# Cross attention over heads: normalising by a second exponential instead of a reciprocal and a product

**Profiler page.** One profiled execution on the slowest core, in us unless ns is written; L12 is line 12 of the kernel. 1 busy time (PEld: TensorE's weight loads), 2 busy tenths in 40 slices (PEclk: granted clock), 3 DMA queues, 4 the chain that ended last, 5 costly groups with the idle time before them and its releaser, 6 DMA issues.

```text
span 738.6 us, 18064 instructions
## 1 busy us (share of the span) xinstructions
PE 601.4 (81%) x7604; PEld 358.1 (48%) x7604; DVE 544.1 (74%) x820; ACT 334.6 (45%) x468; POOL 444.9 (60%) x307
## 2 busy tenths in 40 slices
PE   5879999999999999999999984436666878464695
PEld 2525656566665656666565422225555656341231
DVE  2757778778777877877771587999999999965432
ACT  3525565555656555565652462122224242425641
POOL 4105766676676667667676006999999999810000
PEclk9759999999999999999999996555566565655589
DMA  8031332332332333223320000000000000000001
GB/s 273 0 86 45 87 76 62 82 85 62 72 87 66 71 81 88 65 67 88 78 54 2 0 1 2 2 0 3 1 2 2 2 2 2 1 2 0 1 14 43
DMA packets 32881, 32.47 MB, mean 44 GB/s; under 512 B 5313, under 2 KB 30754, under 8 KB 32802
## 3 DMA queue, kind: packets, MB, share of 16 engines
q1 hardware_dynamic: 32802, 31.33, 17.0%
HBM read 5.04 MB, written 1.05 MB: 8 GB/s over the span
## 4 chain that ended last, share of the span: by engine, by line
PE 51%; DVE 23%; POOL 14%; issue 6%; ACT 4%; DMA 1%; DVEq 0%; SPq 0%; POOLq 0%; ACTq 0%
PE ps L1032 48%; DVE m_q L780 5%; POOL xn_hi L374 4%; POOL xs L380 4%; POOL xs L376 2%; DVE xm L846 2%; DVE xsum L851 2%; PE ps L1176 2%; DVE r L857 2%; POOL r L384 2%; POOL xn_lo L384 1%; DVE parts L736 1%; DVE xe L736 1%; DVE xrec L853 1%; DMA xT<-in_x 1%
## 5 line engine op out<-in xcount | busy, mean ns | idle before, releaser
L351 POOL TENSOR_TENSOR r<-r 128x1024 f16<-128x1024 f32 x128 | 239.6, 1893 | 136.2 <-ACT r L495 136.2
L780 DVE TENSOR_REDUCE m_q<-ps 128x2 f32<-128x1024 f32 x128 | 156.3, 1221 | 62.1 <-PE ps L1032 62.1
L1032 PE MATMUL ps<-r 96*128 96x64 f16 (+3 forms) x1536 | 171.8, 282 | 18.4 <-ACT xe L565 16.9
L495 ACT ACTIVATE r<-ps 128x1024 f32<-128x1024 f32 x128 | 126.2, 1011 | 67.8 <-PE ps L1032 67.8
L1032 PEld LDWEIGHTS ps<-r 96*128 96x128 f16 (+3 forms) x1536 | 85.9, 115 | 94.9 <-issue 27.2
L1032 PE MATMUL ps<-v_hi,r 128*128 128x65 f16 x2048 | 103.9, 194 | 0.4 <-POOL r L351 0.4
L1032 PEld LDWEIGHTS ps<-v_hi,r 128*128 128x128 bf16 (+1 forms) x2048 | 97.9, 97 | 7.9 <-issue 6.8
L565 ACT ACTIVATE xe<-ps 128x1024 f32<-128x1024 f32 x40 | 40.9, 1023 | 131.6 <-DVE r L857 70.8
L1032 PE MATMUL ps<-v_lo,r 128*128 128x64 f16 x1024 | 99.7, 192 | 0.0
L1032 PEld LDWEIGHTS ps<-v_lo,r 128*128 128x128 bf16 x1024 | 93.5, 98 | 0.2
L374 POOL TENSOR_TENSOR xn_hi<-xe 128x512 f32<-128x512 f32 x40 | 50.5, 1263 | 48.5 <-ACT xe L565 48.4
(11 more groups left out here) (196 smaller groups left out, 1198.3 us busy)
## 6 DMA issues: line engine op xcount, KB each, us to landing
r<-parts SPq DMA_DIRECT2D x96, 128.0 KB, 2.5
r<-xe SPq DMA_DIRECT2D x96, 128.0 KB, 2.4
xT<-in_x SPq DMA_DIRECT2D x4, 256.0 KB, 4.2
r<-m_row SPq DMA_DIRECT2D x64, 1.0 KB
out_T<-xT SPq DMA_DIRECT2D x4, 256.0 KB
r<-in_wq SPq DMA_DIRECT2D x1, 512.0 KB, 6.0
r<-in_wk SPq DMA_DIRECT2D x1, 512.0 KB, 6.8
r<-in_wv SPq DMA_DIRECT2D x1, 512.0 KB, 7.6
```

Of the source, the lines that this page charges most:

```text
L351: pool.tensor_tensor(prob_lo[:, h, tiles, :], prob[:, h, tiles, :], prob_hi[:, h, tiles, :], ALU.subtract).then_inc(lo_pool, 1)
L495: act.activation(prob[:, h, 2 * half:2 * half + 2, :], st[half], ACT.Exp, scale=DH ** -0.5).then_inc(exp_done[half], 1)
L780: dve.tensor_reduce(m_q[:, slot, :, q], ps[:, 5:7, :], AX_X, ALU.max).then_inc(max_done, 1)
L1032: return pe.matmul(o, lhsT, rhs, start=start, stop=stop, skip_group_check=True)
```

**Old kernel.**

| what | before |
|---|---|
| time, median of 3 runs | 738.07 us (735.99 to 738.17) |
| the profiled execution's own time | 740.44 us |
| its span in the trace | 738.6 us |
| mean granted clock of TensorE | 0.825 |
| busy over the span: PE, DVE, POOL, ACT | 601.4, 544.1, 444.9, 334.6 us |
| 0 to 440 us: granted clock | 0.97 |
| 475 to 512 us: granted clock | 0.50 |
| 535 to 660 us: granted clock | 0.61 |

**Task.**

```python
energy = jnp.einsum('bhqd,bhkd->bhqk', Qh, Kh) * scale      # 16 heads of 8, scale 8 ** -0.5
attn = jax.nn.softmax(energy, axis=1)
out = jnp.einsum('bhqk,bhkd->bhqd', attn, Vh)
out = out.transpose(0, 2, 1, 3).reshape(b, -1, D_MODEL)
return out @ Wo_w.T + Wo_b
```

**Modification.** The scale 8 ** -0.5 is folded into the query projection. The first exponential is written with the heads innermost and is only summed, by one VectorE reduction. ScalarE takes the logarithm of the sum twice, once written as f16 and once as f32; GpSimd subtracts the two for the low half. TensorE subtracts both halves from the energies still in PSUM, and a second exponential writes the weights already normalised. GpSimd splits off the low halves of all 16 heads. The energies rotate through three slots instead of two, so the batch work shares one bank. The high and low half of the values lie side by side, so four products of 16 or 8 columns replace six of 8, and VectorE adds the two halves when it takes the tile out of PSUM. A table set that holds both Ln and Exp is loaded at the start.

```diff
-    pool.tensor_tensor(xs8[:, :, :], e[:, 0:8, :], e[:, 8:16, :], ALU.add).then_inc(x_tree, 1)
-    pool.tensor_tensor(xs4[:, :, :], xs8[:, 0:4, :], xs8[:, 4:8, :], ALU.add).then_inc(x_tree, 1)
-    pool.tensor_tensor(xs2[:, slot, :, :], xs4[:, 0:2, :], xs4[:, 2:4, :], ALU.add).then_inc(x_sum, 1)
+    pool.tensor_tensor(xlog_lo[:, w % 2, :], xlog[:, w % 2, :], xlog_hi[:, w % 2, :],
+                       ALU.subtract).then_inc(x_lo, 1)
...
+    for heads in (slice(0, 8), slice(8, 16)):
+        pool.tensor_tensor(lo[:, heads, cols], a[:, heads, cols], hi[:, heads, cols],
+                           ALU.subtract).then_inc(x_low, 1)
...
+            act.preload_act_table_set("natural_log_exp_and_others")
...
+    act.activation(xe[:, w % 2, :, :], slot_of(w).rearrange("p a (h q) -> p q (a h)", q=64), ACT.Exp).then_inc(x_exp, 1)
...
+    act.activation(xlog_hi[:, w % 2, :], xsum[:, w % 2, :], ACT.Ln).then_inc(x_log, 1)
+    act.activation(xlog[:, w % 2, :], xsum[:, w % 2, :], ACT.Ln).then_inc(x_log, 1)
...
+    act.activation(a[:, :, cols], slot_of(w).rearrange("p a (h q) -> p (a h) q", q=64), ACT.Exp).then_inc(x_exp2, 1)
...
+                exp_first(w - 1)
+                exp_second(w - 2)
+                log_sum(w - 1)
...
-    dve.tensor_tensor(xsum[:, :], xs2[:, slot, 0, :], xs2[:, slot, 1, :], ALU.add).then_inc(x_add, 1)
-    dve.reciprocal(xrec[:, slot, :], xsum[:, :]).then_inc(x_rec, 1)
-    dve.tensor_tensor(a[:, :, cols], xe[:, slot, :, :],
-                      xrec[:, slot, :].unsqueeze(1).broadcast_to([128, XH, 64]), ALU.mult).then_inc(x_norm, 1)
-    dve.tensor_tensor(lo[:, 0:8, cols], a[:, 0:8, cols], hi[:, 0:8, cols], ALU.subtract).then_inc(x_lo_d, 1)
+    dve.tensor_reduce(xsum[:, w % 2, :], xe[:, w % 2, :, :], AX_X, ALU.add).then_inc(x_sum, 1)
...
+    dve.tensor_reduce(xo[:, n % KT, :].rearrange("p (h d) -> p h d", h=XH), o.rearrange("p h two d -> p h d two"),
+                      AX_X, ALU.add).then_inc(x_out, 1)
...
+            def shift_log(w):
+                pe.wait_ge(x_exp, w + 1)
+                pe.wait_ge(x_lo, w + 1)
+                for half in range(2):
+                    o = slot_of(w)[:, half, :].rearrange("p (h q) -> p h q", q=64)
+                    for part in (xlog_hi, xlog_lo):
+                        last = mm(o, minus_ident16[:, :], part[:, w % 2, :].unsqueeze(1).broadcast_to([128, 8, 64]),
+                                  False, part is xlog_lo)
+                last.then_inc(x_shift2, 1)
...
-                    mm(o, xa_hi[s][:, h, :], v_h, h == 0, False)
-                    mm(o, xa_hi[s][:, h, :], v_l, False, False)
-                    mm(o, xa_lo[s][:, h, :], v_h, False, False)
-                    mm(o, left_hi[:, h, cols], l_h, False, False)
-                    mm(o, left_hi[:, h, cols], l_l, False, False)
-                    last = mm(o, left_lo[:, h, cols], l_h, False, True)
+                    mm(both, xa_hi[s][:, h, :], xv[:, b, h, :, :], h == 0, False)
+                    mm(high, xa_lo[s][:, h, :], xv[:, b, h, 0, :], False, False)
+                    mm(both, left_hi[:, h, cols], xvl[:, b, h, :, :], False, False)
+                    last = mm(high, left_lo[:, h, cols], xvl[:, b, h, 0, :], False, True)
...
+            for w in range(UNITS + 4):
+                energies(w)
+                weighted(w, 0)
+                shift_log(w - 2)
+                weighted(w, 1)
...
+                shift_max(w)
```

More of the change, by code:

```diff
@@ L69, in decoder @@
         minus_ident = sb("minus_ident", [128, 128], BF16)
+        minus_ident16 = sb("minus_ident16", [128, 128], F16)
         ones_row = cst[:, 384:512]
@@ L159, in decoder @@
         k_stack = sb("k_stack", [XR, XG, XT * 128], F16)
[L160 to L163, removed]
+        xv = sb("xv", [128, B, XH, 2, XD], F16)
+        xvl = sb("xvl", [128, B, XH, 2, XD], F16)
         xm = sb("xm", [128, 2, 64], BF16)
[L165 to L171, removed]
+        xe = xe_f32[:, 0:2 * XH * 64].rearrange("p (s q h) -> p s q h", s=2, h=XH)
+        xsum = sb("xsum", [128, 2, 64], F32)
+        xlog = sb("xlog", [128, 2, 64], F32)
+        xlog_hi, xlog_lo = sb("xlog_hi", [128, 2, 64], F16), sb("xlog_lo", [128, 2, 64], F16)
+        xscore = sb("xscore", [128, TT, E], F32)
         xa0 = sb("xa0", [128, XH, 128], F32)
@@ L230, in decoder @@
             "proj_o", "resid", "pe_ln2", "act_ln2", "normed", "xq_done", "xq_parts"))
[L231 to L234, removed]
+        xq_high, xq_high_dve, xq_scaled = sem("xq_high"), sem("xq_high_dve"), sem("xq_scaled")
+        e_done, x_max, x_shift, x_exp, x_sum, x_log, x_lo, x_shift2, x_exp2, x_low = (sem(n) for n in (
+            "e_done", "x_max", "x_shift", "x_exp", "x_sum", "x_log", "x_lo", "x_shift2", "x_exp2", "x_low"))
         x_pv, x_out, x_turned, x_T, x_proj, resid2, pe_ln3, act_ln3, normed3, scored = (sem(n) for n in (
             "x_pv", "x_out", "x_turned", "x_T", "x_proj", "resid2", "pe_ln3", "act_ln3", "normed3", "scored"))
-        g1_out = sem("g1_out")
+        g1_out, kept = sem("g1_out"), sem("kept")
         w_mix, z1_hi, z2_hi, z1_lo, z2_lo = (sem(n) for n in ("w_mix", "z1_hi", "z2_hi", "z1_lo", "z2_lo"))
@@ L256, in decoder, with weights_of, slot_of @@
         UL, UM = T // 64, B * T // 64
+        UNITS = UL + UM
+        TILES = UM // 2
+        def weights_of(w):
+            if w < UL:
+                return left, left_hi, left_lo, slice(64 * w, 64 * w + 64)
+            n = (w - UL) // 2
+            return xa[n % 2], xa_hi[n % 2], xa_lo[n % 2], slice(64 * (w % 2), 64 * (w % 2) + 64)
+        def slot_of(w):
+            return ps[:, 2 * (w % 3):2 * (w % 3) + 2, :]
         block = stack.enter_context(nc.Block())
@@ L382, in weights_low @@
[L382 to L410, removed]
@@ L411, in _ @@
-            main_low(UL + UM - 1, 7)
+            for w in range(UNITS + 1):
+                if w < UNITS:
+                    pool.wait_ge(x_log, 2 * w + 2)
+                    if w >= 2:
+                        pool.wait_ge(x_shift2, w - 1)
+                    pool.tensor_tensor(xlog_lo[:, w % 2, :], xlog[:, w % 2, :], xlog_hi[:, w % 2, :],
+                                       ALU.subtract).then_inc(x_lo, 1)
+                if w == 0:
+                    continue
+                a, hi, lo, cols = weights_of(w - 1)
+                pool.wait_ge(x_exp2, w)
+                for heads in (slice(0, 8), slice(8, 16)):
+                    pool.tensor_tensor(lo[:, heads, cols], a[:, heads, cols], hi[:, heads, cols],
+                                       ALU.subtract).then_inc(x_low, 1)
@@ L547, in query_high @@
                                bias=xb_qk[:, 0, g:g + 1]).then_inc(xq_high, 1)
+            act.wait_ge(xq_scaled, 2)
             squares_2(0)
@@ L558, in _, with exp_first @@
                 query_high(j)
-            def exp_unit(w, slot, first=False):
+            def exp_first(w):
+                if not 0 <= w < UNITS:
+                    return
                 act.wait_ge(x_shift, w + 1)
[L563 to L576, removed]
+                if w >= 2:
+                    act.wait_ge(x_sum, w - 1)
+                act.activation(xe[:, w % 2, :, :], slot_of(w).rearrange("p a (h q) -> p q (a h)", q=64), ACT.Exp).then_inc(x_exp, 1)
@@ new lines, in log_sum, with exp_second @@
+            def log_sum(w):
+                if not 0 <= w < UNITS:
+                    return
+                act.wait_ge(x_sum, w + 1)
+                if w >= 2:
+                    act.wait_ge(x_shift2, w - 1)
+                act.activation(xlog_hi[:, w % 2, :], xsum[:, w % 2, :], ACT.Ln).then_inc(x_log, 1)
+                act.activation(xlog[:, w % 2, :], xsum[:, w % 2, :], ACT.Ln).then_inc(x_log, 1)
+            def exp_second(w):
+                if not 0 <= w < UNITS:
+                    return
+                act.wait_ge(x_shift2, w + 1)
+                n = (w - UL) // 2
+                if n >= 2:
+                    act.wait_ge(x_pv, n - 1)
+                a, hi, lo, cols = weights_of(w)
+                act.activation(a[:, :, cols], slot_of(w).rearrange("p a (h q) -> p (a h) q", q=64), ACT.Exp).then_inc(x_exp2, 1)
@@ L578, in turned_out @@
             def turned_out(b):
                 act.wait_ge(x_turned, b + 1)
-                if not isinstance(b, int) or b:
+                if b:
                     act.wait_ge(x_proj, b)
                 act.activation(xoT[:, :], ps[:, 7, :], ACT.Copy).then_inc(x_T, 1)
[L585 to L612, removed]
+            for w in range(UNITS + 2):
+                since = w - 2 * UL - 4
+                if since >= 0:
+                    b = since // 8
+                    if since % 8 == 1:
+                        turned_out(b)
+                    if since % 8 == 3:
+                        squares_3(b)
+                    if since % 8 == 4:
+                        logs_3(b)
+                        scale_3(b)
+                exp_first(w - 1)
+                exp_second(w - 2)
```

(178 more changed lines are left out.)

84 lines of the change are left out of this document (26 added, 58 removed).

**Effect.** The kernel now needs 6.3% less time.

| what | before | after |
|---|---|---|
| time, median | 737.08 us (735.99 to 738.17) | 690.24 us (689.6 to 691.13) |
| ratio to before, 95% interval | | 0.9365 [0.9343, 0.9387] |
| span of the profiled execution | 738.6 us | 688.0 us |
| mean granted clock of TensorE over the span | 0.825 | 0.922 |
| first maximum over the heads | 446.15 us | 444.06 us |

The last four rows are worked out from the start times of VectorE's rows in the two traces, and their differences make up the whole change of the span: 2.09 + 43.61 + 1.87 + 3.03 = 50.60 us. (The profiled execution of before took 740.44 us, 3.4 us above the median, so the spans lie further apart than the medians do, 46.8 us.) Nearly all of it lies between the first and the 40th unit, where a step takes 188.59 / 39 = 4.84 us before and 144.98 / 39 = 3.72 us after.

What follows compares the result with a forecast made beforehand. VectorE and GpSimd were taken to bound the kernel before, the new chain the one after: 40 x (4.9 - 3.7) = 48 us less, 3 fewer for tables, 4 more for the pipeline, 738 - 47 = 691 us, range 670 to 716.

Steps and rivals of the forecast that it cites:

- Which engines paced the kernel before: In the forty units of 64 queries, VectorE and GpSimd together set the pace, one unit every 4.90 us.
- The clock: TensorE's granted clock, 0.61 in the long stretch of cross attention, was expected to rise with fuller work for most of it.
- The strongest way to slower: TensorE's clock stays low, it takes 5.2 us a unit, kernel ends at 750 us; slower by over 0.3%: 0.06.
- The new chain: Per unit: subtraction of logarithms, second exponential, logarithms, low half, hand-overs; next subtraction after 3.2 to 4 us, 3.7 taken.
- The work of each engine: Per unit after the change: VectorE about 2.7 us, GpSimd 3.3 to 3.6, ScalarE 2.6, TensorE near 3 at full clock.
- The sum: Whole kernel: 48 us less from forty units, some 3 fewer by table sharing, 4 more for the pipeline: 691 us.
- Ln and Exp sharing a table: Sharing one table between the two functions was to save some 3 us over the kernel.
- Filling and draining: The longer pipeline over the forty units was to cost 4 us more at its start and end.

Runs made afterwards that it cites:

- the run with the sums moved: Kernel before, first exponential written heads innermost, one VectorE reduction replacing GpSimd's tree and VectorE's last sum, no second exponential: 748.36 us, ratio 1.0156.

**Why the prediction was right, and where its terms were off.**

The main cause is that the change takes the normalising and the sum over the heads off VectorE and GpSimd, the two engines that set the pace before. Between 520 and 600 us they were busy for 96% and 97% of the time, and a unit took 4.84 us on the mean. The change moves that work (the sum of the heads, the reciprocal, the product) to TensorE, ScalarE and one VectorE reduction; TensorE and ScalarE were busy for 72% and 32% and had the room. VectorE fell to 68% busy, GpSimd to 59% and a step to 3.72 us, 43.6 us less over the 39 steps out of 50.6 us in the spans.

That the gain needs VectorE's relief is shown. With idle reductions of 1.73 us a unit put on VectorE, and nothing else of the change undone, the changed kernel went from 690.2 to 713.6 us and a step to 4.26 us; with 2.26 us a unit it took 733.6 us against 736.0 of before, and a step 4.76 us.

But VectorE's own work was not all that held the kernel before. These are rows of its trace (start us, us, engine, line, operation, tiles), VectorE's sum of the heads and the residual that came once a batch, then GpSimd's first and last addition of the tree:

```profile
589.66 0.74 DVE L878 SCALAR_TENSOR_TENSOR xT<-ps,xb_o,xT 128x512 f32<-128x512 f32 x1
...
591.46 0.49 DVE L851 TENSOR_TENSOR xsum<-xs 128x64 f32<-128x64 f32 x1
...
595.72 1.15 DVE L851 TENSOR_TENSOR xsum<-xs 128x64 f32<-128x64 f32 x1
```

```profile
590.60 1.27 POOL L374 TENSOR_TENSOR xn_hi<-xe 128x512 f32<-128x512 f32 x1
...
595.52 1.26 POOL L374 TENSOR_TENSOR xn_hi<-xe 128x512 f32<-128x512 f32 x1
...
597.66 1.36 POOL L380 TENSOR_TENSOR xs<-xs 128x128 f32<-128x128 f32 x1
```

VectorE's sum of 64 columns ended 0.07 to 0.09 us after GpSimd's first addition in each of the first 38 units, whether it started early or late. It took 1.15 us in most units, and 0.28 to 0.95 us in those where VectorE came later, for instance because of the residual. GpSimd's first addition began every 4.90 to 4.93 us through all the units of the batches, while VectorE's maxima came 4.06 to 5.53 us apart. GpSimd's last addition took 1.36 us beside VectorE's product and 0.45 us in the first unit, with VectorE idle. So the rows of both engines held waits for the other, and the beat of 4.9 us was that of the pair.

Without the wait in its sum VectorE's unit was 4.06 us long (from 556.10 to 560.16, with a sum of 0.28 us). The smaller dose brought the first units of the changed kernel, which have no batch work between them, to 3.97 us, nearly the same, and from the first maximum to the 40th that kernel took 166.2 us, against 188.6 before and 145.0 after. So, by estimate, about half of the 43.6 us is VectorE's own work, and the other 22 us went with the waits between VectorE and GpSimd. That second half is read from the rows and not shown by a run: the third slot, the merged products and the clock differed as well.

- *Which engines paced the kernel before*: VectorE and GpSimd together, the prediction said, and the rows above bear it out. It took the durations of the rows for work, though: GpSimd's addition of 128 columns, 1.34 us, counted as one of the larger steps of the tree, where 0.45 us was work. With GpSimd's tree taken away, and VectorE's own work raised to 4.78 us a unit by a slower product, the kernel before took 748.4 us, so that run doesn't tell what GpSimd's relief is worth. Whether VectorE's relief alone would have been stopped by GpSimd wasn't tried.
- *The clock*: it was expected to rise with fuller work, and it rose from 0.61 to 0.95 over the batches. A higher clock by itself is not the cause: with idle products in the kernel before, it rose to 0.84, GpSimd's additions still came every 4.9 us in most units, and the kernel took 742.9 us. That the changed kernel needs it is likely, as TensorE is busy for 84% of the stretch at 0.95, but no run held it down. The strongest way to slower, a clock that stays low, didn't come about.
- *The new chain*: a return to the next subtraction after 3.2 to 4 us, through subtraction, second exponential, logarithms and low half, was forecast and 3.7 us taken; 3.72 us was measured. But the chain as forecast left out a member. In the short one of two units followed through the trace it took 3.02 us; in the long one, 4.44 us, the weighted products and their wait of 1.24 us for GpSimd's low half stood in it too. With the products issued behind the subtraction a step fell to 3.30 us and the kernel to 672.3 us. The 3.7 us was the mean of a loop that was shorter and a wait that wasn't seen, so it was right by luck.
- *The work of each engine*: VectorE 2.7 us a unit forecast, 2.5 measured (68% of 3.72); ScalarE 2.6 and 2.4; TensorE near 3 and 3.1. (TensorE's 3.5 us and four passes of 0.48 us add up to 5.4 us at the clock of before, where the prediction wrote near 5.) GpSimd was mis-sized: 3.3 to 3.6 us forecast with the 1.48 us of before for each subtraction, some 2.4 measured, because the same subtraction now takes 1.04 us.
- *The sum*: 48 us from the units, 43.6 measured. Ln and Exp sharing a table were put at 3 us. The trace before has 23 table loads of 1.28 us, among them some at changes between the two functions in the second layer norm, between the units and ahead of the gates; the trace after has 7 in all, none of them between 2 and 617 us. The units start 2.1 us earlier and the part behind them is 3.0 us shorter. That these 5.1 us are the tables' was read from the traces, not run by itself, and holds better for the second part: from the first gate reduction to the end the three runs with the old tables took 88.8 to 89.3 us and the five with the shared table 85.5 to 86.8, but the first maximum came at 444.4 to 446.2 us in the former and at 442.5 to 445.2 in the latter. The Trainium skill ("ScalarE: Activation LUTs", What ACT_TABLE_LOAD costs) gives about 1283 ns for a load; the trace agrees. Filling and draining were put at 4 us more; from the 40th maximum to the gates it became 1.9 us shorter instead (13.0 to 15.8 us in the five runs, 15.1 before). The errors (4.4 us too much, 2.1 too little, 5.9 too little) lead from the 47 us forecast to the 50.6 us between the two spans; the medians of the times lie 46.8 us apart. That the forecast of 691 us came within 1 us of the 690.24 us measured is luck: these errors cancel in part, and the profiled execution of before was 3.4 us above the median.
- *The merged products* were in no term of the sum. With six products again the changed kernel took 699.5 us, so they are worth about 9 us there, the fall of the clock from 0.95 to 0.84 included: TensorE stands in the new loop.

What stays open is how the gain divides between VectorE and GpSimd, and the price of the third slot, which no run took away. The full diff also writes out the loops over the units, where before had counted loops on three engines, and lets VectorE copy each batch's expert scores out of PSUM; no run priced these.

**What to carry to other kernels.**

Where two engines are full and two others half idle, a step that turns elementwise work of the full ones into passes of the idle ones can pay even if it adds work in all; put idle work back on a full engine, in doses, to see how much of the gain needs its relief. A row of a full engine can hold a wait for the other: look for a small operation that takes longer than a large one, or that takes a different time from unit to unit, as the sum of 64 columns did here (0.28 to 1.15 us), before adding rows up as work. Once no engine is full, read the loop: follow one unit through its engines and look for a wait that stands in an in-order engine ahead of work it has nothing to do with; moving two lines of the issue order was worth about 17 us here. Where an engine's rows follow one another without a gap, its load is added up by the distance of their starts, as the durations overlap a little (rows of 1.21 us started 1.13 us apart).

**What the runs showed of the hardware.**

- GpSimd's subtraction of 512 columns took 1484 ns beside VectorE's subtraction of two SBUF operands, and 1040 ns beside VectorE's reductions; in the run with the sums moved, again beside reductions, 1039 ns. Before, VectorE's sum of 64 columns took 1.15 us in most units, ending with GpSimd's addition, and 0.28 to 0.95 us in others. GpSimd's addition of 128 columns took 1.36 us beside VectorE's product and 0.45 us with VectorE idle. The Trainium skill ("SBUF — State Buffer", SBUF: two separate sides) tells of a port pair that GpSimd and a VectorE operation with two SBUF inputs hold in turn, for a whole instruction; these rows agree, though no run took the contention away by itself.
- VectorE's product of 1024 columns took 1.23 us reading adjacent f32 and 1.89 us reading them 64 bytes apart, with GpSimd idle for that operation. The reduction over the heads in PSUM, whose elements lie 256 bytes apart, took 1.22 us, no more than the one from adjacent SBUF elements, 1.21 us.
- A second exponential of the same 1024 columns costs ScalarE 1.02 us, and the two logarithms of 64 columns 0.25 us each, with no table load between the functions.
